# One transfer of 126 rows and one of two rows per slot for the rolled factors of a linear attention, and another order of work at the ends of its groups

## The chip, the core and the metric

The kernel runs on one core of one Trainium2 chip. The metric is the device time of one execution in microseconds. The core has five engines with queues of their own that run in order: TensorE (PE, matmuls, with PEld for its weight loads), VectorE (DVE), ScalarE (ACT), GpSimd (POOL) and SyncE (SP), which here only issues DMA transfers. They meet through semaphores alone.

## The reference

A small vision transformer: a patch embedding, then two layers of attention and feed-forward, each with a residual and a layer norm. The change lies in the attention of the second layer, a delta-rule linear attention over 32 positions with 8 heads. Keys and queries are passed through `_dpfp`: 64 numbers become 128 by relu of both signs, and the features are the products of these 128 with themselves rolled by one and by two, 256 in all. Cut to what matters:

```python
def _dpfp(x):                                   # N_ROLL = 2
    x = jnp.concatenate([jax.nn.relu(x), jax.nn.relu(-x)], axis=-1)
    x = jnp.concatenate([x * jnp.roll(x, i, axis=-1) for i in range(1, N_ROLL + 1)], axis=-1)
    return x / x.sum(-1, keepdims=True)
...
q, k, v, beta = jnp.split(qkvb, [D_HEAD, 2 * D_HEAD, 3 * D_HEAD], axis=-1)
q = _dpfp(q)
k = _dpfp(k)
denom_acc = jnp.cumsum(k, axis=0)
denominator = jnp.einsum('lbhd,lbhd->lbh', denom_acc, q)[..., None]
def step(W, inp):
    qt, kt, vt, bt = inp
    v_old = jnp.einsum('bhd,bhde->bhe', kt, W)
    delta = bt * (vt - v_old)
    W = W + jnp.einsum('bhd,bhe->bhde', kt, delta)
    out = jnp.einsum('bhd,bhde->bhe', qt, W)
    return (W, out)
_, out = jax.lax.scan(step, W0, (q, k, v, beta))
out = SCALE * out / (denominator + EPS)
attn_out = jnp.einsum('lbe,de->lbd', out, W_o)
x = h + attn_out
...
h = layernorm(patch embedding of x)             # 32 images, 36 tokens each, 128 features
h = layernorm(h + _L0_attn_ref(h)); h = layernorm(h + _L0_ffn_ref(h))
h = layernorm(h + _L1_attn_ref(h)); h = layernorm(h + _L1_ffn_ref(h))
```

## The kernel before

The 1152 tokens stand as nine tiles of 128. The second attention walks over three **groups** of three tiles (384 tokens) and, in a group, over 8 heads with two sides each: key (even) and query (odd). One head and side of one group is a **slot**; there are 48, numbered k. A slot goes through five queues:

- PE projects it (`project_features`, L788): 128 weight columns by 384 tokens into PSUM. Columns are ordered by `turns` in `pack`: the 64 features, and the 64 rolled by two.
- ACT writes relu of plus and of minus it side by side into a 128x768 buffer `halves` (`relu_parts`, L1285 and L1286). The two columns where the roll wraps change sign ahead of time (`wrapped`, with `edges_ready`).
- SP copies rows of `halves` into `turned` (L359 to L361, through `load`, L320): partner rows of the products come to lie at the same partition. Three transfers, of 64, 63 and 1 row of 3 KB.
- DVE multiplies `halves` by `turned` (`product`, L1925) into features `featT`, when the slot's semaphore `turned0` to `turned4` has 48 more.
- PE makes a head's Gram blocks of 32 positions from two slots (`gram`, L805), and every four heads the sums for the denominator (`query_sums`, L816, and `query_sums_T`, L824).

Buffers turn in a ring of five, and PE projects three slots ahead. Everything else is written by hand between the slots, in a loop over k on each of PE, ACT and DVE. When a group's Gram blocks are there, DVE scales and masks them (`group_scales`, L1948; `decayed_gram`, L1968 and L1970; `causal_scores`, L1976), turns them (`to_lanes`, L1982), and solves a 16-step elimination (`solve_rows`, L1989 and L1991, 14 pairs of short instructions). It turns the result back (`columns_from_lanes`, L1997; `rows_from_lanes`, L2002). PE joins the two halves of each block of 32 (`couple_halves`, L844, then after a copy by ACT `couple_rows`, L856), and DVE ends that with `couple_halves`, L2008, which posts `solved`. Then for each tile: `solve_all` (PE L876), `delta_of` (ACT L1311), `outputs` (PE L896, DVE L2019 to L2024, ACT L1319 for the later tiles), `outputs_T` (PE L906, ACT L1326), `project` (PE L912, L914), and three DVE steps (`add_projected`, `norm_affine`, `last_norm`). `values` (PE L830) and `scaled_values` (DVE L1960) give the right sides.

Groups 0 and 1 do this inside the slots of the next group; for group 2 it stands after the last slot. There the order of calls is written out line by line on each engine, and a call waits behind all that stands ahead of it. SP has the three 2 MB expert weights (`w1`, `w3`, `w2`) of the last layer behind the slots, each behind a wait: `w1` for the last product, `w3` for the last `solve_all`, `w2` for the last `project`. Their space is that of `turned`, `halves` and the outputs. The last layer's experts start at PE L1086.

## Time and profile before

| what | value |
|---|---|
| three runs | 548.71, 546.07, 547.75 us, median 547.75 |
| the profiled execution | 547.23 us |
| its span, first to last instruction | 545.4 us |
| busy | PE 464.2 us (85%), DVE 361.9 (66%), ACT 210.7 (39%), POOL 59.9 (11%) |
| chain that ended last | PE 48%, DVE 30%, issue 10%, ACT 5%, DMA 2%, SP's queue 2% |
| costliest group of DVE | L1925 x48, 45.5 us busy, 18.6 us idle before them |
| transfers per slot | 192, 189 and 3 KB, 48 of each |
| PE's share of one `solve_all` or `outputs`, 64 matmul instructions | 1.1 us where PE is dense, up to 1.96 us elsewhere |
| first matmul of the last layer's experts | 473.6 us |

The span is what the trace covers; 1.8 us lie around it. The slots run from 252.6 us (first product) to 370.3 us (last one), what follows of group 2 to 437.2 us, and the last layer from there. Busy shares are means over stages with different limits, so the stages are read one by one.

### The profile page before, as it was taken

The page shows a single profiled execution, that of the slowest core. Times are in us where ns is not written, and L with a number is a line of the kernel's source. Part 1 is how long each engine was busy: PE and PEld are TensorE (multiplying, and loading weights), DVE is VectorE, ACT ScalarE, POOL GpSimd, SP SyncE. Part 2 cuts the span into 40 slices and gives each one's busy share as a digit, 9 for nine tenths or more (in the row PEclk, how much of TensorE's full clock was granted, in tenths as well). Part 3 has the DMA queues.
Part 4 walks back from the last instruction along what each step waited for, and adds up shares of the span by engine and source line. Part 5 has one row for each costly group of instructions (what it writes and reads, how often), then busy time and mean ns, then how long its engine had stood idle before and what let it go on. Part 6 is the DMA issues. An engine that isn't in the chain of part 4 may idle for free.

```text
span 545.4 us, 14347 instructions
## 1 busy us (share of the span) xinstructions
PE 464.2 (85%) x5907; PEld 320.7 (59%) x5907; DVE 361.9 (66%) x880; ACT 210.7 (39%) x441; POOL 59.9 (11%) x88
## 2 busy tenths in 40 slices
PE   7989779789979889898978679786578799999996
PEld 3555444347922229695634345564267676799995
DVE  0469997799759997556338958992682547224574
ACT  1136812336585425415444434341033452334410
POOL 0010021104106000020000000010002210100012
PEclk9999998989988999998789889898768989999998
DMA  8999000000020000006666654544000440000001
GB/s 256 429 415 209 2 1 2 0 1 1 2 79 1 0 1 2 1 1 168 164 176 166 183 164 126 141 120 157 2 4 5 158 154 1 1 1 1 2 1 43
DMA packets 14624, 45.56 MB, mean 84 GB/s; under 512 B 3600, under 2 KB 6288, under 8 KB 13664
## 3 DMA queue, kind: packets, MB, share of 16 engines
q1 hardware_dynamic: 14560, 44.65, 26.4%
q8 instruction: 47, 0.77, 0.6%
q14 instruction: 17, 0.14, 0.1%
HBM read 25.17 MB, written 0.59 MB: 47 GB/s over the span
## 4 chain that ended last, share of the span: by engine, by line
PE 48%; DVE 30%; issue 10%; ACT 5%; DMA 2%; SPq 2%; POOL 1%; DVEq 1%; ACTq 0%; POOLq 0%
PE ps L658 6%; PE ps L1086 5%; PE ps L643 5%; PE ps L683 4%; PE ps L788 4%; DVE regA L1925 3%; PE ps L1098 3%; DVE regA L1905 2%; PE ps L1051 2%; DMA regA<-in_patches 2%; SPq L320 2%; PE ps L805 2%; DVE HA L1537 2%; DVE lower L1991 2%; PE ps L950 2%
## 5 line engine op out<-in xcount | busy, mean ns | idle before, releaser
L1925 DVE TENSOR_TENSOR regA<-regW 128x768 f32<-128x768 f32 x48 | 45.5, 955 | 18.6 <-DMA regW<-regW 17.9
L788 PE MATMUL ps<-regW 128*128 128x384 f32 x96 | 45.4, 581 | 2.1 <-DVE hscs L1941 1.3
L1905 DVE COPY_PREDICATED regA<-ball,ps 128x768 f32<-128x768 int32 x45 | 40.6, 1002 | 4.5 <-ACT ball L1259 4.5
L1285 ACT ACTIVATE regW<-ps 128x384 f32<-128x384 f32 x48 | 23.6, 492 | 50.6 <-PE ps L788 34.9
L805 PEld LDWEIGHTS ps<-regA 128*32 128x32 f32 x1152 | 19.0, 117 | 26.1 <-DVE regA L1925 20.0
L2149 DVE TENSOR_TENSOR regA<-ps,regA 128x512 f32<-128x512 f32 x16 | 11.1, 692 | 34.2 <-ACT regA L1422 34.2
L1495 POOL TENSOR_TENSOR rstd<-rstd,mhalf 128x1 f32<-128x1 f32 x36 | 21.1, 585 | 111.2 <-DVE rstd L1837 90.7
L805 PE MATMUL ps<-regA 128*32 128x65 f32 x1152 | 23.1, 233 | 11.9 <-DVE regA L1925 11.8
L723 PE MATMUL ps<-ohs,regA 128*128 128x384 bf16 x96 | 25.9, 354 | 7.7 <-DVE regA L1905 1.4
L683 PE MATMUL ps<-ball,regW 128*128 x256 | 30.8, 280 | 1.0 <-DVE ball L1910 0.6
L1228 ACT ACTIVATE ball<-ps 128x128 f32 x80 | 22.2, 278 | 24.5 <-PE ps L683 15.9
L1086 PE MATMUL ps<-ball,regW 128*128 x256 | 31.1, 275 | 0.5 <-issue 0.5
L683 PEld LDWEIGHTS ps<-ball,regW 128*128 128x128 f32 x256 | 29.8, 191 | 2.5 <-issue 2.4
L1086 PEld LDWEIGHTS ps<-ball,regW 128*128 128x128 f32 x256 | 29.8, 192 | 1.1 <-issue 1.1
L417 PE MATMUL ps<-zb,oneb 128*128 128x512 bf16 x120 | 29.4, 392 | 0.0
L643 PE MATMUL ps<-ball 128*128 128x384 bf16 x162 | 27.5, 326 | 0.0
L788 PEld LDWEIGHTS ps<-regW 128*128 128x128 f32 x96 | 17.4, 214 | 14.1 <-issue 5.4
L1259 ACT ACTIVATE ball<-ball,cst 128x1152 int32<-128x1152 f32 x15 | 18.8, 1254 | 16.9 <-DVE regA L1905 16.9
L1871 DVE COPY regA<-ps 128x128 f32 x64 | 18.7, 291 | 9.2 <-DVE regA L1871 1.8
L1286 ACT ACTIVATE regW<-ps 128x384 f32<-128x384 f32 x48 | 23.4, 488 | 0.0
L643 PEld LDWEIGHTS ps<-ball 128*128 128x128 bf16 x162 | 15.5, 98 | 10.4 <-issue 0.2
L1508 POOL TENSOR_TENSOR HA<-HA,rows 128x128 f32<-128x128 f32 x9 | 5.7, 638 | 142.3 <-PE ps L914 142.3
(322 smaller groups left out, 940.1 us busy)
## 6 DMA issues: line engine op xcount, KB each, us to landing
regW<-regW SPq DMA_DIRECT2D x48, 192.0 KB
regW<-regW SPq DMA_DIRECT2D x48, 189.0 KB
regW<-in_w SPq DMA_DIRECT2D x3, 2048.0 KB, 8.7
regW<-in_wd SPq DMA_DIRECT2D x1, 4096.0 KB, 18.8
regW<-in_wu SPq DMA_DIRECT2D x1, 4096.0 KB, 29.0
regA<-in_tab SPq DMA_DIRECT2D x2, 1024.0 KB, 18.5
regA<-in_patches SPq DMA_DIRECT2D x1, 1296.0 KB, 10.0
regW<-in_qkw SPq DMA_DIRECT2D x1, 1024.0 KB, 5.2
```

The costliest lines, as they stand in the source:

```text
L417: nc.tensor.matmul(ps[:, o:o + 512], oneb[:], zb[:], start=True, stop=True)
L643: last = nc.tensor.matmul(ps[:, 1536 + g * 512:1536 + g * 512 + 384], parts[i][:, t * 128:(t + 1) * 128], perms[t % 4][:, g * 384:(g + 1) ...
L658: last = nc.tensor.matmul(ps[:, o:o + 128], unperm[s_][:, i * 128:(i + 1) * 128], yrows[:, s_, :], start=(s_ == 0), stop=(s_ == NT - 1))
L683: last = nc.tensor.matmul(ps[:, o:o + 128], wt, B[4][:, bass.ds(at[i], 128)], start=True, stop=True)
L723: nc.tensor.matmul(ps[:, o:o + 384], tab_hi[:, w:w + 128], ohs[:, cols_], start=True, stop=False)
L788: post(nc.tensor.matmul(unit_at(n, 0, 384), w_heads[:, i % 2 * NH + i // 2, :], xT[:, a * 128:b * 128], start=True, stop=True), "unit_ps")
L805: last = nc.tensor.matmul(ps[32 * b:32 * b + 32, o:o + 65], f[:, s_, c, 0:32], f[:, s_, c, :], start=(s_ == 0), stop=(s_ == 1))
L1086: last = nc.tensor.matmul(ps[:, o:o + 128], wt, B[4][:, bass.ds(starts[k % 4], 128)], start=True, stop=True)
L1285: nc.scalar.activation(h[:, 0:384], unit_at(n, 0, 384), ACT.Relu).then_inc(S["relu_done"], 1)
L1286: nc.scalar.activation(h[:, 384:768], unit_at(n, 0, 384), ACT.Relu, scale=-1.0).then_inc(S["relu_done"], 1)
L1905: post(nc.vector.copy_predicated(dst, m.unsqueeze(1).to_broadcast([128, 2, 384]), src), "tab_used")
L1925: post(nc.vector.tensor_tensor(featT[:, r % 6, :, :, 0 if side else 33:32 if side else 65], a, b, ALU.mult), "feat_done")
```

## The change

A slot's columns now stand in another order: `turns` lays the features out so that, with the two signs, the partner of nearly every row is its next one. Row p of `turned` takes row p + 1 of `halves` for p = 0 to 125, in one transfer, and rows 126 and 127 take rows 61 and 63 in a second one. The semaphore target falls from 48 to 32 per slot. The sign change covers columns 0 and 64 to 95, in two activations.

`w1` and `w3` both wait for the 18th half of `outputs` (`o_ps` 18), `w2` as before.

The rest is order. At a group's end the coupling of the group before comes in two pieces of 12 blocks (slots 14 and 15) and no longer in three of 8; for group 2 it is done inside the loop. DVE's `query_sums` and `group_scales` come one product later. After the last slot DVE starts the elimination of group 2 ahead of `couple_halves(1)`, and takes the outputs of tiles 3, 4 and 5 between its steps; `causal_scores(2)` comes behind it. PE transposes and projects tiles 3 and 4 ahead of coupling group 2, and projects tile 5 inside it.

```diff
--- before.py
+++ after.py
@@ -356,12 +356,10 @@
                     if k >= RING:
                         sp.wait_ge(S["feat_done"], k - RING + 1)
                     sp.wait_ge(S["relu_done"], 2 * k + 2)
-                    load(dst[HD:2 * HD, :], src[0:HD, :], name)
-                    load(dst[0:HD - 1, :], src[1:HD, :], name)
-                    load(dst[HD - 1:HD, :], src[2 * HD - 2:2 * HD - 1, :], name)
-                sp.wait_ge(S["feat_done"], SLOTS)
+                    load(dst[0:126, :], src[1:127, :], name)
+                    load(dst[126:128, :], src[61:64:2, :], name)
+                sp.wait_ge(S["o_ps"], 2 * NT)
                 load(w1, A["w1"], "in_ffn2")
-                sp.wait_ge(S["e_ps"], NT)
                 load(w3, A["w3"], "in_ffn2")
                 sp.wait_ge(S["y_ps"], NT)
                 load(w2, A["w2"], "in_ffn2")
@@ -963,7 +961,7 @@
                     elif k == 4:
                         outputs_T(c)
 
-            pe.wait_ge(S["edges_ready"], 1)
+            pe.wait_ge(S["edges_ready"], 2)
             project_features(0)
             unsort(0, 7)
             project_features(1)
@@ -999,16 +997,13 @@
                 output_step(g, i)
                 if g == 2 and i < 3:
                     couple_rows(0, 8 * i, 8 * i + 8)
-                if g == 1 and i >= 13:
-                    couple_halves(0, 8 * (i - 13), 8 * (i - 13) + 8)
-                if g == 2 and i >= 14:
-                    couple_halves(1, 8 * (i - 14), 8 * (i - 14) + 8)
+                if g and i >= 14:
+                    couple_halves(g - 1, 12 * (i - 14), 12 * (i - 14) + 12)
             query_sums(2, 1)
-            couple_halves(1, 16, 24)
             gram(2, NH - 1)
+            query_sums_T(2, 1)
+            couple_rows(1, 0, 8)
             outputs_T(2)
-            couple_rows(1, 0, 8)
-            query_sums_T(2, 1)
             couple_rows(1, 8, 16)
             values(2, 0)
             couple_rows(1, 16, 24)
@@ -1019,18 +1014,18 @@
             outputs(3)
             solve_all(5)
             outputs(4)
+            outputs(5)
             outputs_T(3)
-            outputs(5)
-            couple_halves(2, 0, 12)
             project(3)
-            couple_halves(2, 12, 24)
             outputs_T(4)
             project(4)
+            couple_halves(2, 0, 12)
+            outputs_T(5)
+            couple_halves(2, 12, 24)
+            project(5)
             couple_rows(2, 0, 12)
-            outputs_T(5)
             couple_rows(2, 12, 24)
             solve_all(6)
-            project(5)
             solve_all(7)
             outputs(6)
             solve_all(8)
@@ -1267,8 +1262,8 @@
             rows_out(0)
             post(nc.scalar.activation(HB[:, 0:NT, :], HB[:, 0:NT, :], ACT.Copy, scale=2.0), "twice_ready")
             act.wait_ge(S["in_heads"], 16)
-            wrapped = w_heads[:, :, 2 * HD - 2:2 * HD]
-            nc.scalar.activation(wrapped, wrapped, ACT.Copy, scale=-1.0).then_inc(S["edges_ready"], 1)
+            for c in (slice(0, 1), slice(64, 96)):
+                nc.scalar.activation(w_heads[:, :, c], w_heads[:, :, c], ACT.Copy, scale=-1.0).then_inc(S["edges_ready"], 1)
             if stop == 3:
                 return
 
@@ -1370,8 +1365,8 @@
                     outputs_T(c)
                 if g == 1 and i == 15:
                     copy_pairs(0)
+            copy_pairs(1)
             copy_sums(2, 1)
-            copy_pairs(1)
             copy_gram(2, NH - 1)
             outputs_T(2)
             delta_of(3)
@@ -1380,10 +1375,10 @@
             scale_outputs(3)
             outputs_T(3)
             scale_outputs(4)
-            copy_pairs(2)
             outputs_T(4)
             scale_outputs(5)
             outputs_T(5)
+            copy_pairs(2)
             delta_of(6)
             delta_of(7)
             scale_outputs(6)
@@ -1916,7 +1911,7 @@
             def product(k):
 
                 r, side = divmod(k, 2)
-                dve.wait_ge(S[f"turned{k % RING}"], 48 * (k // RING + 1))
+                dve.wait_ge(S[f"turned{k % RING}"], 32 * (k // RING + 1))
                 if r >= 6:
                     dve.wait_ge(S["gram_ps"], r - 5)
                     if side == 0:
@@ -2045,12 +2040,11 @@
             own(nc.vector.memset(inverse_rows, 0.0))
             for g in range(3):
                 for i in range(2 * NH):
-                    if g and i == 0:
-                        query_sums(g - 1, 1)
                     if i == 10:
                         query_sums(g, 0)
                     product(g * 2 * NH + i)
-                    if g and i == 0:
+                    if g and i == 1:
+                        query_sums(g - 1, 1)
                         group_scales(g - 1)
                     if g == 2 and i == 2:
                         couple_halves(0)
@@ -2079,33 +2073,34 @@
                             add_projected(c - 1)
                         if c and k == 1:
                             norm_affine(c - 1)
-            couple_halves(1)
             query_sums(2, 1)
             group_scales(2)
             decayed_gram(2)
             to_lanes(2)
-            solve_rows(1, 5)
+            solve_rows(1, 3)
+            couple_halves(1)
             scaled_values(2, 0)
             scaled_values(2, 1)
+            solve_rows(3, 5)
+            add_projected(2)
             solve_rows(5, 8)
-            add_projected(2)
-            causal_scores(2)
+            outputs(3)
+            norm_affine(2)
             solve_rows(8, 10)
-            norm_affine(2)
+            outputs(4)
+            last_norm(2)
             solve_rows(10, 12)
-            last_norm(2)
-            outputs(3)
+            outputs(5)
             solve_rows(12, 15)
             columns_from_lanes(2)
             rows_from_lanes(2)
-            outputs(4)
-            outputs(5)
-            couple_halves(2)
+            causal_scores(2)
             add_projected(3)
             add_projected(4)
             norm_affine(3)
             add_projected(5)
             norm_affine(4)
+            couple_halves(2)
             last_norm(3)
             norm_affine(5)
             outputs(6)
@@ -2211,7 +2206,7 @@
     o["tab"] = tab.transpose(1, 3, 0, 2).reshape(E0, -1)
     w = a["L1_attn_W_qkvb"].reshape(NH, 3 * HD + 1, 128)
     q = np.arange(HD)
-    turns = np.concatenate([q, np.roll(q, -2)])
+    turns = np.concatenate([q[-1:], q[1:], q[0::2], q[:1], q[1:-1:2]])
     o["qkw"] = np.concatenate([w[:, i * HD + turns].reshape(NH * 2 * HD, 128) for i in range(2)], axis=0).T
     o["vbw"] = np.concatenate([w[:, 2 * HD:3 * HD].reshape(NH * HD, 128), w[:, 3 * HD]], axis=0).T
     o["wo"] = a["L1_attn_W_o"].T.reshape(4, 128, 128).transpose(1, 0, 2).reshape(128, -1)
```

SP at the start of the slots. `regW` holds `halves` and `turned`, and the last figure is the columns in fp32. Before:

```order
L320 DMA regW<-in_qkw 128x2048
L320 DMA regW<-regW 64x768
L320 DMA regW<-regW 63x768
L320 DMA regW<-regW 1x16x48
L320 DMA regW<-regW 64x768
L320 DMA regW<-regW 63x768
L320 DMA regW<-regW 1x16x48
```

After:

```order
L320 DMA regW<-in_qkw 128x2048
L320 DMA regW<-regW 126x768
L320 DMA regW<-regW 2x768
L320 DMA regW<-regW 126x768
L320 DMA regW<-regW 2x768
```

Three transfers of a slot have become two.

PE from the end of the slots to the coupling of group 1. L805 is a Gram step, L896 `outputs(2)`, L844 `couple_halves(1)`, L816 and L824 `query_sums(2, 1)` and its transposes, L906 `outputs_T(2)`, L856 `couple_rows(1)`, L830 `values(2, 0)`. Before:

```order
L844 MATMUL ps<-ball 32x16 x32
L805 MATMUL ps<-regA 32x65 x24
L896 MATMUL ps<-rk,ball 32x65 x32
L844 MATMUL ps<-ball 32x16 x32
L816 MATMUL ps<-regA 32x384 x8
L844 MATMUL ps<-ball 32x16 x32
L805 MATMUL ps<-regA 32x65 x24
L906 MATMUL ps<-cst,regW 128x128 x4
L856 MATMUL ps<-ball 32x16 x32
L824 MATMUL ps<-cst,regW 128x128 x3
L856 MATMUL ps<-ball 32x16 x32
L830 MATMUL ps<-vbw,regW 128x512 x2
```

After, two line numbers lower (L842 for L844, L854 for L856):

```order
L842 MATMUL ps<-ball 32x16 x48
L803 MATMUL ps<-regA 32x65 x24
L894 MATMUL ps<-rk,ball 32x65 x32
L842 MATMUL ps<-ball 32x16 x48
L814 MATMUL ps<-regA 32x384 x8
L803 MATMUL ps<-regA 32x65 x24
L822 MATMUL ps<-cst,regW 128x128 x3
L854 MATMUL ps<-ball 32x16 x32
L904 MATMUL ps<-cst,regW 128x128 x4
L854 MATMUL ps<-ball 32x16 x32
L828 MATMUL ps<-vbw,regW 128x512 x2
```

The coupling's first part now ends ahead of the query sums, and the transposed sums (L822) stand ahead of the rows' coupling.

DVE after the last outputs in the loop. L2008 is `couple_halves(1)`, L1941 and L1948 are the query sums and `group_scales(2)`, L1968 and L1970 `decayed_gram(2)`, L1982 `to_lanes(2)`, L1989 and L1991 the elimination. Before:

```order
L2008 SCALAR_TENSOR_TENSOR ball<-ps,ball 128x24x16
L1941 TENSOR_SCALAR hscs<-ps 128x3x4
L1948 RECIPROCAL hscs<-regW 128x3x8
L1951 TENSOR_TENSOR hscs<-hscs,beta 128x3x8
L1952 TENSOR_TENSOR hscs<-hscs 128x3x8
L1968 TENSOR_TENSOR ball<-regW,hscs 128x768
L1970 TENSOR_TENSOR gk<-ball,cst 128x768
L1982 STREAM_TRANSPOSE lower<-gk 128x1024
L1989 TENSOR_TENSOR k<-lower 128x28
L1991 TENSOR_TENSOR lower<-lower,k 128x2x14
L1989 TENSOR_TENSOR k<-lower 128x52
```

After, five lines lower:

```order
L1936 TENSOR_SCALAR hscs<-ps 128x3x4
L1943 RECIPROCAL hscs<-regW 128x3x8
L1946 TENSOR_TENSOR hscs<-hscs,beta 128x3x8
L1947 TENSOR_TENSOR hscs<-hscs 128x3x8
L1963 TENSOR_TENSOR ball<-regW,hscs 128x768
L1965 TENSOR_TENSOR gk<-ball,cst 128x768
L1977 STREAM_TRANSPOSE lower<-gk 128x1024
L1984 TENSOR_TENSOR k<-lower 128x28
L1986 TENSOR_TENSOR lower<-lower,k 128x2x14
L1984 TENSOR_TENSOR k<-lower 128x52
L1986 TENSOR_TENSOR lower<-lower,k 128x2x2x13
L2003 SCALAR_TENSOR_TENSOR ball<-ps,ball 128x24x16
```

`couple_halves(1)` (now L2003) has moved behind seven instructions of group 2 and two steps of its elimination.

PE at the coupling of group 2. L896 is `outputs(4)` or `outputs(5)`, L844 `couple_halves(2)`, L912 and L914 a `project`, L906 an `outputs_T`, L856 `couple_rows(2)`. Before:

```order
L896 MATMUL ps<-regW,ball 32x65 x32
L906 MATMUL ps<-cst,regW 128x128 x4
L896 MATMUL ps<-regW,ball 32x65 x32
L844 MATMUL ps<-regW,ball 32x16 x48
L912 MATMUL ps<-HA,cst 128x128
L914 MATMUL ps<-wo,key 128x128 x4
L844 MATMUL ps<-regW,ball 32x16 x48
L906 MATMUL ps<-cst,regW 128x128 x4
L912 MATMUL ps<-HA,cst 128x128
L914 MATMUL ps<-wo,regW 128x128 x4
L856 MATMUL ps<-ball 32x16 x48
L906 MATMUL ps<-cst,regW 128x128 x4
L856 MATMUL ps<-ball 32x16 x48
```

After:

```order
L894 MATMUL ps<-regW,ball 32x65 x64
L904 MATMUL ps<-cst,regW 128x128 x4
L910 MATMUL ps<-HA,cst 128x128
L912 MATMUL ps<-wo,key 128x128 x4
L904 MATMUL ps<-cst,regW 128x128 x4
L910 MATMUL ps<-HA,cst 128x128
L912 MATMUL ps<-wo,regW 128x128 x4
L842 MATMUL ps<-regW,ball 32x16 x48
L904 MATMUL ps<-cst,regW 128x128 x4
L842 MATMUL ps<-regW,ball 32x16 x48
L910 MATMUL ps<-HA,cst 128x128
L912 MATMUL ps<-wo,regW 128x128 x4
L854 MATMUL ps<-ball 32x16 x96
```

One projection stands in the coupling now, where two stood.

## Rows read from the trace of the kernel before

**Rows 1.** Windows by stage: us, busy by engine (instructions), PE clock, DMA share, GB/s.

```profile
252.60:286.40 33.80, 27.79 (x419) 16.61 (x418) 15.24 (x18) 16.17 (x40) 0.00 (x0) 0.80 0.64 173
286.40:320.90 34.50, 25.08 (x521) 14.05 (x520) 31.62 (x60) 15.24 (x38) 0.00 (x0) 0.95 0.64 178
...
407.90:418.80 10.90, 9.61 (x412) 8.67 (x412) 1.41 (x9) 5.08 (x19) 0.45 (x1) 0.78 0.02 5
418.80:437.20 18.40, 14.43 (x443) 12.68 (x444) 11.94 (x55) 7.81 (x23) 6.36 (x13) 1.00 0.34 118
```

**Rows 2.** Chain of waits in group 0: start, us, what; one slot's transfers.

```profile
272.84 0.58 SPq L320
...
273.48 0.76 SPq L320
...
274.29 0.53 SPq L320
...
274.93 0.65 SPq L320
```

**Rows 3.** Timeline, slots 9 and 15: relu and product; last column idle before, releaser.

```profile
266.11 0.48 ACT L1286 ACTIVATE regW<-ps 128x384 f32<-128x384 f32 x1
...
270.67 0.96 DVE L1925 TENSOR_TENSOR regA<-regW 128x768 f32<-128x768 f32 x1 [2.09 <-DMA regW<-regW]
...
275.44 0.48 ACT L1286 ACTIVATE regW<-ps 128x384 f32<-128x384 f32 x1
...
285.73 0.96 DVE L1925 TENSOR_TENSOR regA<-regW 128x768 f32<-128x768 f32 x1 [3.15 <-DMA regW<-regW]
```

**Rows 4.** Waits in 252.6 to 286.4: total us, times, longest.

```profile
PEld ps L805 <- DVE regA L1925: 7.1, 4, 3.1
```

**Rows 5.** DMA packets in 255 to 288.

```profile
DMA packets 2648, 5.70 MB, mean 173 GB/s; under 512 B 823, under 2 KB 823, under 8 KB 2643
```

**Rows 6.** Timeline at the end of group 1: PE and DVE.

```profile
319.32 0.91 PE L788 MATMUL ps<-regW 128*128 128x384 f32 x2
...
328.34 0.17 DVE L1941 TENSOR_SCALAR hscs<-ps 128x12 f32<-128x12 f32 x1 [7.23 <-PE ps L824]
```

**Rows 7.** Timeline of DVE from the last product on.

```profile
369.30 0.96 DVE L1925 TENSOR_TENSOR regA<-regW 128x768 f32<-128x768 f32 x1
...
385.93 0.56 DVE L2008 SCALAR_TENSOR_TENSOR ball<-ps,ball 128x384 f32<-128x384 f32 x1 [13.93 <-PE ps L856]
...
392.00 0.21 DVE L1991 TENSOR_TENSOR lower<-lower,k 128x52 f32<-128x52 f32 x1
...
406.79 1.04 DVE L2002 STREAM_TRANSPOSE ball<-lower 128x512 f32<-128x512 f32 x1
```

**Rows 8.** Chain of waits after the slots: PE's stalls and the values.

```profile
375.08 3.69 issue
...
381.31 3.71 PE ps L830 x4
...
425.74 1.43 issue
```

**Rows 9.** Chain of waits at the coupling of group 2.

```profile
409.40 0.73 PE ps L912 x2
410.13 1.71 PE ps L914 x8
...
413.11 0.60 PE ps L906 x4
...
413.73 0.61 ACT regW L1326
...
418.26 0.57 DVE regW L2008
```

**Rows 10.** Timeline of SP, and the issue's row of the page.

```profile
370.29 67.27 SPq L320 DMA_DIRECT2D regW<-in_w  x3
...
regW<-in_w SPq DMA_DIRECT2D x3, 2048.0 KB, 8.7
```

## The prediction

> **What bounds the kernel now.** I first read the windows by stage, then the chain of waits and the timeline inside each stage. The profiled execution took 547.2 us, of which the span is 545.4 us, against a median of 547.75 for the runs; all sums below are made against 547.2. The work that the change touches runs from 252.6 to 437.2 us, and three different things bound it.
>
> In group 0 nobody is full: DVE is busy 15.2 of 33.8 us, PE 27.8 at a granted clock of 0.80 [rows 1]. The chain of waits passes SP's queue there. One slot's three issues take 0.58, 0.76 and 0.53 us, and the next slot's first starts 2.09 us after this one's [rows 2]. How far SP falls behind stands in the timeline. Slot 9's relu ends at 266.59, and its product starts at 270.67, 4.1 us later: that is three issues and a landing. Slot 15's relu ends at 275.92, but its product starts at 285.73, 9.8 us later [rows 3]. So a queue of slots has formed before SP. PE in turn waits 7.1 us for products before its Gram steps [rows 4].
>
> In group 1 DVE is busy 31.6 of 34.5 us [rows 1]: the transfers have landed before DVE asks, and a quicker one gives nothing. At its end DVE stands idle 7.23 us until PE has the transposed query sums [rows 6].
>
> After the last product, which ends at 370.26, PE and DVE take turns, each idle while the other works. DVE waits 13.93 us for the coupling of group 1. Only at 386.49 does it start group 2's scales and its elimination, which ends with the last transpose at 407.83 [rows 7]. Then PE couples group 2 until 418.26 [rows 9], and the last outputs and projections take until 437.2 [rows 1]. These pieces are 15.7, 21.9, 11.0 and 18.4 us.
>
> **The change part by part.**
>
> *Two transfers for three.* No row has an issue of 126 or of two rows. The nearest are the 64 rows at 0.58 to 0.65 and the 63 rows at 0.76 us for the larger, and the single row at 0.53 or again the 0.76 for the smaller [rows 2]. With 0.15 us of gaps a slot costs SP 1.26 to 1.67 us where it cost 2.09. I take 1.5, between the ends, as neither row is closer. PE and ACT hand out a slot every 2 us on the mean of group 0 (relu 9 ends at 266.59, relu 15 at 275.92: 9.3 us for six is 1.6 in the dense part) [rows 3]. So at 1.5 no queue forms, and relu to product falls from up to 9.8 to about 3.5 us. What PE waited for products, 7.1 us [rows 4], then mostly goes, but not all of it: PE's own work, 27.8 of 33.8 us, is the next limit. It leaves at most 6.0. I take 4.5 us, bounds 0 (SP's pace was not what fed PE) and 6.0.
>
> The packets show who carries the rows. In 255 to 288 us there were 2643 packets under 8 KB, 823 of them small [rows 5]. The 1820 large ones are 14.3 slots of 127 rows, and 57 small ones go with a slot. That is 16 for the data of the single row, and 41 for completions. By the Trainium skill (DMA: Bandwidth & Descriptors, "Why a DMA increments its semaphore by 16 and not by 1") a copy uses the largest number of engines up to 16 that divides its slowest dimension: 16, 9 and 16 here, so 41 completions, and the trace agrees. By that rule the first nine engines now carry 4 + 7 = 11 rows a slot, and after the change fourteen engines carry 9, two of them 10, so that the wire gains only a tenth while SP gains a quarter. The sum by it would take 3.5 us instead of 4.5 for this part.
>
> *End of groups 0 and 1.* The coupling starts at slot 14 and no longer at 13, so one projection (0.84 us in the chain, 0.91 in the timeline [rows 6]) stands ahead of PE's wait for DVE. The product that DVE now does ahead of the sums fills its idle time, but the chain there is PE's, so it gives nothing by itself. I take 1.0 us, bounds 0 and 2.
>
> *Last product to coupling of group 1, 15.7 us.* PE stalls 3.69 us here, at 375.08, with nothing that the profile shows to wait for [rows 8]. SP had issued the 2 MB load of `w1` at 370.29, and such a load takes 8.7 us to land [rows 10]. The page lists instruction fetches as DMA queues of their own, so code and weights share the engines, and this is the longest such stall in the stage. The second, 1.43 us at 425.74, stands behind the issue of `w3`. The change takes both loads away from here. The four value matmuls take 3.71 us [rows 8], and with PE less idle ahead of them I count 1.0 less. 15.7 - 3.7 - 1.0 = 11.0, a gain of 4.7. If the stall has another cause, it stays: 1.0.
>
> *Coupling to the end of the elimination, 21.9 us.* DVE's work from 386.49 to 392.21 (scales, mask, first transpose, two steps) now lies in the time when it waited: 5.7 us gone. It needs the Gram copy of the last product, about 3.5 us behind it, and its 5.7 us end at 9.2 of the 11.0, so they are covered with 1.8 to spare. `causal_scores`, a pass of 768 columns like a product's 0.96 us [rows 7], goes behind. Added are the outputs of tiles 4 and 5, four pairs of short DVE instructions, 0.9 us. New are DVE's waits for PE at `outputs` 3, 4 and 5. From the coupling PE needs its project and values (2.4 us), three `solve_all` and three `outputs` at 1.1 to 1.96 us each (the table ahead), and ACT's copies between. That is 10 to 14 us; DVE comes to its last `outputs` after 12. I take 1.1 us of waits, bounds 0 and 4. Sum: 21.9 - 5.7 - 1.0 + 0.9 + 1.1 = 17.2, a gain of 4.7.
>
> *Coupling of group 2, 11.0 us.* The projection of tile 3 (0.73 + 1.71) and the transposes of tile 4 (0.60) leave the chain, and ACT's copy for it (0.61) no longer stands between PE's steps [rows 9]; tile 5's projection takes the place of tile 4's. 11.0 - 2.4 - 0.6 - 0.6 = 7.4. DVE has now 6.6 us of its own ahead of its last step (scores, three `add_projected` of 1.0, two `norm_affine` of 1.3) and waits for the projection of tile 5, so 7.7. A gain of 3.3, bounds 2 and 4.
>
> *Last outputs, 18.4 us.* Tile 5's projection, 1.4 us, is gone from between the solves, and the stall of 1.43 us may go [rows 8]. But PE is busy 14.4 of 18.4 us at full clock [rows 1], and `w1` and `w3` now come together beside the last tiles. I take 1.2 us, bounds -2 and 2.8.
>
> *The rest.* The two sign activations run 13 us before the first projection and cost nothing. The expert weights, 8.7 us each one behind the other, are there some 26 us after the 18th output at the latest [rows 10]. That output ends about 430, so at 456, and the experts start at 473.6.
>
> Sum: 4.5 + 1.0 + 4.7 + 4.7 + 3.3 + 1.2 = 19.4, and 547.2 - 19.4 = 527.8; I say 528.
>
> **The rivals.**
>
> *The transfers give nothing.* The wire, not SP, set the pace: a slot still needs 2 us, or the two-row issue costs over 1.3. For it speaks the DMA share of 0.64 in both windows [rows 1]; against it that relu to product is 4.1 us without a queue. All but the 4.5 us comes: 532.
>
> *PE can't keep up after the slots.* Its clock was 0.78 while it coupled [rows 1], the stall was code and not the load, and DVE's new waits are long. Then 3.7, 3 and 1.2 us of the gain stay away: 536.
>
> *The 126 rows go over few engines.* This one ends slower. A large packet occupies its engine about 0.18 us (share 0.64 of 16 engines for 33.8 us, over some 1900 rows). If the copy ran on 7 engines, 18 rows each would take 3.2 us a slot and 18 more of queueing behind them, against the 2.2 to 2.6 us that a slot takes now; beyond 14 rows an engine the wire bounds all groups. 48 slots at 3.5 us are 168 where they took 118, less 14 for the rest: 583. By the rule above it is 14 engines, which speaks against it.
>
> *The order brings a new wait for the old one.* DVE's elimination is held by PE at each of three outputs and the gain of that part and the next is lost, the loads at the end hold up code: 542.
>
> **How the numbers follow.** The forecast has 0.63 with its own range of 521 to 534. The transfers without effect have 0.10, PE too slow 0.16, a new wait 0.07, few engines 0.04. The range to 8 in 10 is 519 to 539. About 0.5%, 2.7 us, is what a measurement of this kernel can tell from no change. Faster by more: 0.93. Within it: 0.03, from the edge of the new wait. Slower: 0.04.
>
> **What would show it.** Right: SP's slot pitch near 1.5 us, relu to product of slot 15 under 5 us and PE's wait for products in group 0 under 3 us. The last product comes 5 to 6 us earlier. No PE stall over 1.5 us after it, the DVE wait before L2003 under 3 us instead of 13.93, the last transpose about 28 us behind the last product instead of 37.6, and the coupling of group 2 under 8.5 us. Wrong: a slot pitch over 1.9 us; a DVE wait of more than 2 us at an `outputs` inside the elimination; a stall as long as the old one although no load is in flight; waits for the expert weights in the last layer.

## The result and the profile after

The changed kernel takes 532.08 us (median of four runs, 531.71 to 535.76), the kernel before beside it 548.23. The ratio is 0.972 with a 95% interval of 0.965 to 0.978. A second measurement against the kernel before gave 0.975 (0.968 to 0.981). The gain is so some 14 to 16 us, where the forecast said 20. The profiled execution took 535.76 us and was the slowest of its four; the profiled one of the second measurement took 535.08. Both are set here against the 547.23 us of the profiled execution before, piece by piece. Every piece runs between two instructions that can be found in the timeline of DVE or PE.

| piece, us | before | forecast | after | after, second |
|---|---|---|---|---|
| first product to product 15 | 32.9 | | 28.0 | 27.6 |
| first product to product 18 | 40.0 | | 36.9 | 37.3 |
| first product to end of the last | 117.4 | 111.9 | 114.8 | 116.6 |
| last product to coupling of group 1 | 15.7 | 11.0 | 14.1 | 13.1 |
| coupling to last transpose | 21.9 | 17.2 | 16.3 | 16.3 |
| coupling of group 2 | 11.0 | 7.7 | 9.7 | 10.4 |
| last outputs and projections | 18.4 | 17.2 | 18.2 | 17.6 |

The windows by stage of the changed kernel, where [rows 1] has those of before (columns as there). The first is group 0 from its first product to product 15. The others are the four pieces behind the last product.

```profile
254.34:282.31 27.97, 24.59 (x412) 15.59 (x416) 14.37 (x17) 15.23 (x39) 0.00 (x0) 0.82 0.61 200
...
369.20:383.30 14.10, 13.45 (x437) 9.70 (x428) 7.20 (x19) 2.02 (x5) 0.36 (x1) 0.72 0.02 5
383.29:399.55 16.26, 11.47 (x415) 9.15 (x413) 14.89 (x53) 8.16 (x32) 2.01 (x4) 1.00 0.01 3
399.55:409.22 9.67, 7.40 (x398) 6.64 (x398) 5.90 (x23) 1.13 (x3) 3.62 (x7) 0.75 0.02 5
409.22:427.36 18.14, 14.96 (x433) 13.41 (x434) 7.44 (x34) 7.81 (x23) 2.78 (x6) 0.85 0.36 124
```

In group 0 the DMA engines moved 200 GB/s where [rows 1] has 173, at nearly the same share. DVE is busy 14.89 of the 16.26 us of the elimination, so it bounds that piece now. In the two pieces around it PE bounds, at a granted clock of 0.72 and 0.75, that is between its 1.2 and its 2.4 GHz.

Slot 15 in the timeline, as in [rows 3] (relu, product, idle time before it and its releaser), the issues of SP around slot 12, and the waits for transfers and for products from 254.3 to 286:

```profile
276.95 0.48 ACT L1281 ACTIVATE regW<-ps 128x384 f32<-128x384 f32 x1
...
282.31 0.96 DVE L1920 TENSOR_TENSOR regA<-regW 128x768 f32<-128x768 f32 x1 [0.90 <-DMA regW<-regW]
...
271.91 1.53 SPq L320 DMA_DIRECT2D regW<-regW  x2
...
273.48 1.68 SPq L320 DMA_DIRECT2D regW<-regW  x2
...
DVE regA L1920 <- DMA regW<-regW: 13.8, 13, 3.5
...
PEld ps L803 <- DVE regA L1920: 5.3, 5, 2.6
```

From relu to product slot 15 now takes 4.9 us, where it took 9.8. Each of the two SP rows begins with the two-row transfer of a slot: 1.57 us from one to the next is the slot pitch where slots stand back to back, 2.09 before [rows 2]. DVE waits 13.8 us for transfers in this stretch, where the kernel before shows 17.9. PE still waits 5.3 us for products before its Gram steps, 7.1 before [rows 4].

The gain of 4.9 us at product 15 is 3.1 at product 18. The timeline at the end of group 0, first PE, then DVE:

```profile
283.04 0.91 PE L786 MATMUL ps<-regW 128*128 128x384 f32 x2
283.88 0.89 PE L803 MATMUL ps<-regA 128*32 128x65 f32 x48
284.70 0.55 PE L822 MATMUL ps<-cst,regW 128*128 128x128 f32 x3
286.68 0.91 PE L786 MATMUL ps<-regW 128*128 128x384 f32 x2 [1.44 <-DVE hscs L1936]
287.43 2.74 PE L828 MATMUL ps<-vbw,regW 128*128 128x512 f32 x6
...
284.49 2.05 DVE L1920 TENSOR_TENSOR regA<-regW 128x768 f32<-128x768 f32 x2 [1.22 <-DMA regW<-regW]
286.46 0.17 DVE L1936 TENSOR_SCALAR hscs<-ps 128x12 f32<-128x12 f32 x1
...
289.41 0.69 DVE L1955 TENSOR_TENSOR attw<-ps,hscs 128x512 f32<-128x512 f32 x1 [2.14 <-PE ps L828]
```

PE has the transposed sums (L822) at 285.25. DVE takes them (L1936) only at 286.46, for it now does two products first, the second on rows that have just landed. PE waits 1.44 us for DVE, and DVE then 2.14 us for PE's values. At this place the kernel before has a wait of 0.26 us for the sums; the second execution of the changed kernel has 1.80.

Behind the last product the chain of waits reads (start, us, what):

```profile
366.50 2.16 issue
...
371.68 0.65 issue
...
372.99 2.72 PE ps L814 x16
375.71 1.30 PE ps L803 x48
377.01 0.52 PE ps L822 x3
...
377.55 0.17 DVE hscs L1936
...
383.04 0.22 DVE lower L1986
```

PE stalls twice with nothing to wait for, though no weights are in flight. The first stall ends 0.5 us before the last product does (369.15), and the kernel before has one of 1.26 us in its place. Then the query sums (L814), which took 1.54 us before, take 2.8, at the lower clock. DVE gets them at 377.55 after a wait of 5.54 us, and its 5.7 us up to the second elimination step follow.

### The profile page after: what moved, and what is told of

Read it like the earlier page. It is cut to its first block, busy times and chain, and to the rows that moved or that the text cites. A ratio compares the mean times of both kernels' runs of the same rounds, so it can differ in the third digit from the quotient of the medians.

```text
span 533.9 us, 14293 instructions
## 1 busy us (share of the span) xinstructions
PE 459.5 (86%) x5899; PEld 318.4 (60%) x5907; DVE 362.1 (68%) x880; ACT 210.5 (39%) x442; POOL 60.1 (11%) x88
## 4 chain that ended last, share of the span: by engine, by line
PE 45%; DVE 32%; issue 10%; ACT 5%; DMA 4%; POOL 1%; SPq 1%; DVEq 1%; ACTq 0%; POOLq 0%
PE ps L656 6%; PE ps L1081 5%; PE ps L641 5%; DVE regA L1920 4%; PE ps L681 4%; PE ps L1093 3%; DVE regA L1900 2%; PE ps L786 2%; DMA regW<-regW 2%; DVE lower L1986 2%; DMA regA<-in_patches 2%; DVE HA L1532 2%; DVE k L1984 2%; PE ps L1046 2%; PE ps L948 2%
## 5 line engine op out<-in xcount | busy, mean ns | idle before, releaser
L803 PEld LDWEIGHTS ps<-regA 128*32 128x32 f32 x1152 | 19.7, 119 | 23.2 <-DVE regA L1920 17.4
L803 PE MATMUL ps<-regA 128*32 128x65 f32 x1152 | 24.0, 237 | 11.1 <-DVE regA L1920 8.9
L1081 PE MATMUL ps<-ball,regW 128*128 x256 | 31.1, 275 | 0.5 <-issue 0.5
L1081 PEld LDWEIGHTS ps<-ball,regW 128*128 128x128 f32 x256 | 29.8, 192 | 1.1 <-issue 1.1
L415 PE MATMUL ps<-zb,oneb 128*128 128x512 bf16 x116 | 27.3, 379 | 0.2
L641 PEld LDWEIGHTS ps<-ball 128*128 128x128 bf16 x162 | 15.5, 98 | 10.4 <-issue 0.2
L1457 POOL TENSOR_TENSOR rstd<-rstd,mhalf 108x4 f32<-108x4 f32 (+3 forms) x12 | 11.2, 933 | 89.7 <-DVE rstd L1525 89.7
```

The source lines that it names most:

```text
L415: nc.tensor.matmul(ps[:, o:o + 512], oneb[:], zb[:], start=True, stop=True)
L641: last = nc.tensor.matmul(ps[:, 1536 + g * 512:1536 + g * 512 + 384], parts[i][:, t * 128:(t + 1) * 128], perms[t % 4][:, g * 384:(g + 1) ...
L803: last = nc.tensor.matmul(ps[32 * b:32 * b + 32, o:o + 65], f[:, s_, c, 0:32], f[:, s_, c, :], start=(s_ == 0), stop=(s_ == 1))
L1081: last = nc.tensor.matmul(ps[:, o:o + 128], wt, B[4][:, bass.ds(starts[k % 4], 128)], start=True, stop=True)
```

## The experiments

All ratios are against the kernel before on the same chip, with 95% intervals. For a half of a per cent, single runs say little: executions of one kernel scatter by 3 to 10 us. So each experiment is read twice, by its ratio and by its pieces in the profile.

**The transfers alone.** The kernel before with the new row order and the two transfers, the order of work as it was (the part of the edit at the transfers is shown).

```diff
-                    load(dst[HD:2 * HD, :], src[0:HD, :], name)
-                    load(dst[0:HD - 1, :], src[1:HD, :], name)
-                    load(dst[HD - 1:HD, :], src[2 * HD - 2:2 * HD - 1, :], name)
+                    load(dst[0:126, :], src[1:127, :], name)
+                    load(dst[126:128, :], src[61:64:2, :], name)
```

> The kernel before with only the new row order, its two transfers and the sign change; every order of work and the weight loads as before. Theory (SP's queue fed group 0): product 15 comes 28 us behind product 0 instead of 32.9, so 4.5 to 5 us there, nothing in groups 1 and 2, and most of it reaches the end: about 543 us. Rival (PE and the boundary behind group 0 take it back, since DVE and PE wait for each other there): 2 to 3 us, about 545.

Ratio 0.994 (0.990 to 0.998), 3.1 us. Product 15 comes at 27.8 us behind the first, product 18 at 35.5, the last product's end at 114.0: 3.4 us earlier than before. The piece behind it stays at 15.7. In this one execution the coupling of group 2 took 13.2 us at a granted clock of 0.56, where the kernel before has 11.0 at 0.77, with the same work in it. The expectation's theory is met at product 15; the whole gain is nearer to its rival's 2 to 3 us.

**The order alone.** The changed kernel with the old rows and three transfers.

> The kernel after, but with the old row order and the three transfers of 64, 63 and 1 rows. Theory (the two halves of the change add up, the order is worth about 11 us): about 536 to 537 us, product 15 again 33 us behind product 0, and everything behind the last product as in the kernel after. Rival (the order needs the quick transfers, since the products now stand ahead of the sums): over 539 us.

Ratio 0.983 (0.977 to 0.990), 9.1 us. Product 15 comes at 30.2, product 18 at 40.0 and the last product's end at 117.7: the new order alone gains nothing up to there. All its gain lies behind: 14.2, 16.3, 9.3 and 18.9 us, as in the changed kernel. The two parts together make 12.2 us, and 14 to 16 were measured; within the intervals they add up. But the median of 541.06 us is over the 539 that the expectation gave to its rival, that the order needs the quick transfers, so a part of that size isn't excluded.

That product 15 comes at 30.2 and not at 32.9, though the order changes nothing in group 0, goes with PE's clock. Here are the windows of group 0 in the kernel before and, from 252 to 285, in this run:

```profile
252.83:285.73 32.90, 26.95 (x417) 16.61 (x418) 14.37 (x17) 16.12 (x40) 0.00 (x0) 0.80 0.63 172
```

```profile
252.00:285.00 33.00, 24.03 (x424) 13.63 (x423) 16.74 (x19) 16.53 (x41) 0.00 (x0) 0.95 0.65 179
```

So the transfers have to be compared at one clock. From first product to product 15, in all traces but that of the cut at 125 rows:

| form | at 0.80 to 0.84, us | at 0.93 to 0.96, us |
|---|---|---|
| three transfers | 32.9, 32.9, 31.1 | 30.2 |
| two transfers | 28.0, 27.6, 27.8, 28.2, 28.6, 28.1, 28.4 | 25.2 |

The 31.1 is the cut at 112 rows below. The two transfers gain some 5 us at either clock (27.6 to 28.6 against 32.9, 25.2 against 30.2), and the higher clock goes with some 2.7. The right column has one execution each.

**SP's issues or the rows on an engine.** The transfer of 126 rows cut in two in two ways: at 112 rows, and at 125.

```diff
-                    load(dst[0:126, :], src[1:127, :], name)
+                    load(dst[0:112, :], src[1:113, :], name)
+                    load(dst[112:126, :], src[113:127, :], name)
```

The semaphore's target goes back to 48 in both.

> The changed kernel with its transfer of 126 rows cut in two, of 112 and 14 rows, so three issues a slot (112, 14, 2). By the divisor rule these go over 16, 14 and 2 engines: the fullest engine carries 7 + 1 + 1 = 9 rows as now it carries 9 or 10, and 32 completions come instead of 16. If SP's issues set the pace of group 0, it falls back towards the three transfers of the old order: slot pitch 2.0 us instead of 1.57, product 15 at 30 us behind the first instead of 28, the time 2 to 3 us longer. If the rows of the fullest engine set it, nothing changes: pitch above 1.57 only on SP, product 15 at 28, ratio to the kernel before 0.97.

> The changed kernel with its transfer of 126 rows cut in two, of 125 and 1 rows (125, 1, 2). By the divisor rule 125 rows go over 5 engines, 25 rows each; at 0.12 to 0.18 us a row that is 3 to 4.5 us a slot, so the wire sets the pace of all 48 slots: 145 to 216 us where they take 115, and the kernel ends at 562 to 633 us. It is the priced rival of few engines made real. If rows are dealt evenly over the 16 engines whatever their number, only the third issue is felt, as in the cut of 112 and 14: 532 to 536 us.

With 112, 14 and 2 rows the ratio is 0.979 (0.973 to 0.986), by the ratios 2.6 us slower than the changed kernel measured beside it, though the intervals overlap. The last product's end is at 120.3 instead of 116.6. Its chain of waits in group 0 goes through SP, slot after slot:

```profile
278.95 0.61 SPq L320
279.62 0.02 SPq L358
279.67 0.55 SPq L320
280.26 0.80 SPq L320
281.11 0.61 SPq L320
```

The pitch is 281.11 - 278.95 = 2.16 us, and product 15 comes at 31.1. By the divisor rule cited below, the rows on the fullest engine had stayed at nine or ten; SP's third issue brought the queue back.

With 125, 1 and 2 rows there are three issues too, but the ratio is 1.065 (1.057 to 1.074), and the time 587.14 us. Product 15 comes at 50.1, the last product's end at 170.6. The window of this kernel from first product to product 15, its waits in it, and its DMA queue from 255 to 305:

```profile
254.92:304.97 50.05, 29.16 (x416) 17.57 (x416) 14.46 (x16) 16.13 (x39) 0.00 (x0) 0.73 0.33 120
...
DVE regA L1921 <- DMA regW<-regW: 33.4, 14, 3.5
...
q1 hardware_dynamic: 2559, 5.96, 32.8%
```

The DMA share is 0.33, and 5 engines of 16 are 0.31: this fits five that are full and others that are nearly idle. 50.05 us for 15 slots are 3.34 a slot, and for 25 rows on each of five engines 0.13 us a row. By the Trainium skill (DMA: Bandwidth & Descriptors, "Why a DMA increments its semaphore by 16 and not by 1"), the number of engines is the largest up to 16 that divides the slowest dimension; for 125 that is 5, and the share of this trace agrees. Against the cut at 112 rows, with as many issues, this costs 47 us.

**The loads of the weights.** First the kernel before with its loads of `w1` and `w3` moved behind the last outputs, and nothing else; then the changed kernel with these loads put back.

```diff
-                sp.wait_ge(S["feat_done"], SLOTS)
+                sp.wait_ge(S["o_ps"], 2 * NT)
                 load(w1, A["w1"], "in_ffn2")
-                sp.wait_ge(S["e_ps"], NT)
                 load(w3, A["w3"], "in_ffn2")
```

> The kernel before with one edit alone: the loads of w1 and w3 wait until the 18 outputs of the attention layer have been computed, as in the changed kernel. Theory of the prediction: the stall of 3.69 us behind the last product was the load in PE's way, so it goes, last product to coupling of group 1 falls from 15.7 to 12, and the time falls by some 3.5 us, to about 544.5 (ratio 0.993). Rival: the stall belongs to PE's code, not to the load. Then a stall of 3 to 4 us stays in that piece, it stays at 15.7 and the ratio is 1.00. A third case: the loads now land on the last outputs and the time rises by 1 to 3 us.

> The kernel after with w1 loaded behind the last product and w3 behind the last solve, as before. Theory (the 2 MB load held PE's code back and made the stall of 3.69 us): the stall comes back behind the last product, and the time is 2 to 3 us longer, about 535. Rival (PE's code comes no faster in dense stretches, load or not; the kernel after has stalls of 2.16, 1.42 and 1.58 us with no load in flight): no change, 532.

Moved out of the kernel before: ratio 0.994 (0.991 to 0.998), 3.1 us. Last product to coupling of group 1 falls from 15.7 to 12.8, at a clock of 0.87 where the kernel before has 0.78. The stall of [rows 8] stood between two parts of one group of matmuls. Here are these parts in the kernel before, and then the same place with the load moved away (chains of waits):

```profile
374.77 0.32 PE ps L856 x25
...
378.77 0.73 PE ps L856 x39
```

```profile
377.06 0.32 PE ps L855 x25
377.37 1.49 issue
378.87 0.51 PE ps L855 x39
```

The stall is still there, behind the same 25th matmul, but it is 1.49 us and not 3.69. In the run of the transfers alone, where the load is in flight again, it is 3.96 at this place. So the load's share was 2.2 us, and 1.5 belong to something else.

Put back into the changed kernel: ratio 0.971 (0.963 to 0.979), no difference from 0.972 and 0.975. The stalls at L803 and L842 are 1.87 and 0.93 us there, with the load in flight beside the second. The new order has no stall that the load makes long; why, the packets below show. Its coupling of group 2 took 11.6 us at a clock of 0.76, with a stall of 1.74 us in it and no load in flight, where the changed kernel has 9.7 and 10.4.

**What the rest of the stalls is.** The changed kernel with 64 small matmuls and their weight loads more, 128 instructions, in an early stage where PE runs spare products anyway.

```diff
                 for _ in range(n):
                     nc.tensor.matmul(ps[:, 3584:4096], oneb[:], zb[:], start=True, stop=True)
+                if n == 14:
+                    for _ in range(64):
+                        nc.tensor.matmul(ps[0:32, 3584:3600], oneb[:, 0:32], zb[:, 0:16], start=True, stop=True)
```

> The changed kernel with 64 more small matmuls (and their weight loads, so 128 instructions, half of a 16 KB piece of code) into a spare bank, at the first routing, 105 us into the span, where PE runs spare products anyway. Nothing of the attention layer is touched. What is in dispute is the stalls of PE with nothing to wait for behind the last products: 2.16 us before product 47's end and 0.65 behind it in one execution, 1.60 and 0.65 in the other, always at L894 and L803. Theory: they are waits for PE's code, one piece each, so they belong to a place in the code. Then all of them move by about half the distance between two (1.8 us), to other lines, and the size of the last product to coupling piece (14.1 and 13.1 us) changes by 1 us or more either way, the total by 2 us at most. Rival: they belong to what PE executes there (a matmul behind DVE's write, a busy bank). Then they stay at L894 and L803 with 1.6 to 2.2 and 0.65 us. Total 532 to 536, ratio to the kernel before 0.97 to 0.98.

Stalls of PE in the timeline, with their length in brackets: first the changed kernel (second execution), then the one with 128 instructions more. Its lines have numbers higher by 3, so L845 is L842, L857 is L854, L897 is L894 and L907 is L904.

```profile
368.34 0.22 PE L803 MATMUL ps<-regA 128*32 128x65 f32 x1 [1.60 <-issue]
372.00 0.67 PE L842 MATMUL ps<-ball 32*32 32x16 f32 x34 [0.65 <-issue]
392.04 1.11 PE L894 MATMUL ps<-regW,ball 32*32 32x65 f32 x61 [1.60 <-issue]
402.73 0.62 PE L842 MATMUL ps<-regW,ball 32*32 32x16 f32 x31 [1.71 <-issue]
```

```profile
367.17 0.21 PE L897 MATMUL ps<-rk,ball 32*32 32x65 f32 x1 [1.65 <-issue]
375.13 0.53 PE L857 MATMUL ps<-ball 32*32 32x16 f32 x42 [0.90 <-issue]
387.32 2.03 PE L897 MATMUL ps<-regW,ball 32*32 32x65 f32 x125 [1.77 <-issue]
390.78 0.38 PE L907 MATMUL ps<-cst,regW 128*128 128x128 f32 x2 [1.06 <-issue]
406.41 0.76 PE L857 MATMUL ps<-ball 32*32 32x16 f32 x41 [2.77 <-issue]
```

In the first execution of the changed kernel, in the one with the loads put back and in the two with the sums moved (below), the stalls stand before the same L803, L842 and L894 instructions (one of them has no stall at the last), though the times around them differ by some us. With 128 instructions more none of these places has a stall, and others have. They belong to a place in the code, not to what PE does there: PE waits for its instructions. The pieces differ too: last product to coupling 12.1 us instead of 14.1 and 13.1, at a clock of 0.86 where those have 0.72 and 0.77, and coupling of group 2 12.2 instead of 9.7 and 10.4, with the stall of 2.77 in it.

Counting settles it. Take PE's instructions of a trace in order of their starts (matmuls, weight loads and those of its sequencer). In each of the thirteen traces the stalls of 0.6 us or more before a matmul and with no releaser, from the first product on, stand whole multiples of 256 instructions apart, within one. In both executions of the changed kernel those behind the slots are numbers 7097, 7353, 8634, 9146 and 10169. With 128 instructions more they are 7361, 7873, 8641, 8897, 9666 and 10433: the same multiples, 8 further since the other two traces lack 8 records, and other code stands at them.

The ratio is 0.967 (0.962 to 0.972), not told apart from the changed kernel's.

The DMA queues show the code coming. Here is the instruction queue of the kernel before from 366.5 to 384, and then all packets from 371.6 to 376.2, a stretch that ends in the stall (packets, MB, share):

```profile
q8 instruction: 5, 0.08, 1.9%
...
DMA packets 95, 1.56 MB, mean 338 GB/s; under 512 B 0, under 2 KB 0, under 8 KB 0
...
q1 hardware_dynamic: 95, 1.56, 84.5%
```

Five packets of code in 17.5 us are one of 16 KB every 3.5 us, but in the 4.6 us while `w1` fills the engines to 84.5% none begins. The packets and the crossings of 256 instructions, side by side, at the place of the stall of 3.69 us (us from the span's start):

| kernel | `w1` in flight | PE crosses | next packet begins | PE crosses again | stall before it |
|---|---|---|---|---|---|
| before | yes | 372.75 | 376.49 | 378.77 | 3.69 |
| the transfers alone | yes | 370.38 | 374.32 | 376.67 | 3.96 |
| before, loads moved away | no | 375.04 | 376.19 | 378.87 | 1.49 |
| changed, loads put back | yes | 373.26 | 377.08 | 379.52 | 0.22 |
| changed | no | 372.33 | 373.58 | 377.66 | none |

Without the load a packet begins 1.2 us behind the crossing, with it 3.7 to 3.9 us, and where PE stood waiting it went on 2.3 to 2.7 us behind the packet's begin. So even without a load PE gets its next 256 instructions no sooner than some 3.5 to 3.8 us behind a crossing, and if it is done with the last ones earlier, it stalls. In the old order it had needed 2.3 us for those behind 372.75. In the new order the query sums at the low clock stand among them, and they take 5.3 us (372.33 to 377.66). That is why the load that is put back costs almost nothing: its packet is as late, but PE comes for it just when it is there.

By the Trainium skill (Runtime: NRT & Kernel Launch, "Instruction fetch mechanics") an engine's code comes in blocks of 16 KiB, or 256 instructions, over a DMA queue of its own, and the cost of crossing a block is mostly hidden. The trace agrees with the size. It doesn't agree that the cost is hidden here: in dense code of small matmuls several crossings cost PE 1.3 to 2.8 us each, and the measurement decides.

**The wait at the end of the groups.** The changed kernel with DVE's query sums between the first and the second product of a group; it ran twice.

```diff
+                    if g and i == 1:
+                        query_sums(g - 1, 1)
                     product(g * 2 * NH + i)
                     if g and i == 1:
-                        query_sums(g - 1, 1)
                         group_scales(g - 1)
```

> The kernel after with DVE's query sums of the group before between the first and the second product of a group instead of behind the second. Theory (in the kernel after PE stood 1.44 us for them at 286.7, since DVE waited for the second product's rows): DVE takes the sums at about 285.3 instead of 286.5, the values follow, and 1.0 to 1.3 us reach the end: about 531. Rival (DVE is full in groups 1 and what is won is lost in its queue): no change.

> The changed kernel with the query sums between the first and the second product of a group, measured beside the two others and again beside the kernel before. Its last product came 4.9 us earlier than in the changed kernel, but its coupling of group 2 took 12.2 us and not 9.7, with PE at 1.2 GHz all through it. If the clock there is what the busier PE of its slots pays for, both come again: last product at 109 to 111 us behind the first, the piece at 11.5 us or more, ratio 0.966 to 0.970. If that was chance, the piece comes back at 10 and the ratio is 0.963.

Ratios 0.967 (0.960 to 0.975) and 0.972 (0.969 to 0.976). From product 15 to product 18 it takes 8.0 and 7.6 us, where the changed kernel takes 8.9 and 9.7. PE's wait for DVE in the timeline of the first of the two:

```profile
282.00 0.91 PE L786 MATMUL ps<-regW 128*128 128x384 f32 x2 [0.26 <-DVE hscs L1936]
```

So the wait of 1.44 us is 0.26, in the second execution and in the run below too. The last product's end comes at 109.9 and 112.8 us instead of 114.8 and 116.6, but of the first, 2.7 us stand already at product 15 (25.2 us, clock 0.93), ahead of the edit; and the run below, with the same edit, has 114.0. At the end of group 1 no trace but that of the cut at 125 rows has such a wait, and from product 31 to 34 the same new order takes 11.7 to 14.1 us in different runs and the old one 12.6 to 14.5, so nothing can be read there. The ratios don't tell the edit from no change. My expectation that PE pays for this with its clock fell with the second execution. The coupling of group 2, here of the first and then of the second (windows):

```profile
393.82:406.02 12.20, 11.48 (x408) 10.52 (x408) 5.89 (x24) 2.78 (x11) 3.66 (x7) 0.50 0.01 4
```

```profile
394.76:405.29 10.53, 8.18 (x401) 7.40 (x399) 5.90 (x24) 1.57 (x5) 3.63 (x7) 0.69 0.02 5
```

The same instructions keep PE busy for 11.48 us at a clock of 0.50 and for 8.18 at 0.69; at 0.50 it shows no stall, and the whole piece is 1.7 us longer.

**A projection moved out of the coupling.** The same kernel with tile 5's projection behind the first solve of group 2, on PE (shown) and on DVE.

```diff
             couple_halves(2, 12, 24)
-            project(5)
             couple_rows(2, 0, 12)
             couple_rows(2, 12, 24)
             solve_all(6)
+            project(5)
```

> The changed kernel with two edits: the query sums between the first and the second product of a group (as in the run of that edit alone), and the projection of tile 5, on PE and DVE, behind the first solve of group 2 instead of ahead of its coupling, where it stood in the kernel before. Theory: project(5) is 2.44 us at the low clock (0.73 and 1.71) on the chain through the coupling of group 2, and PE has holes of 0.6 to 1 us behind the solves in which it fits. So the coupling of group 2 is 2.0 to 2.4 us shorter and the last outputs 1 to 1.5 longer, 1 us faster than with the first edit alone, ratio 0.966 where it had 0.967. Rival: PE bounds both pieces and the sum doesn't change, 0.968; or DVE's addition of tile 5 between the solve and the outputs costs 1 us, 0.970.

Ratio 0.969 (0.965 to 0.974). The coupling of group 2 took 11.9 us and the last outputs 20.1, 32.0 together, where the two runs without this edit had 29.8 and 28.4. The clock was 0.50 in the coupling again. Against the run with the same clock there, the coupling is only 0.3 us shorter, though PE is busy 9.6 us in it and no longer 11.5, and the last outputs are 2.5 longer. So the theory fell. The rival's unchanged sum isn't what this execution shows either, and the ratio fits all three forecasts, so what bounds the two pieces together stays open. Neither this nor the moved sums makes a version that measures faster than the changed kernel.

## Why the prediction was right, and where it was off

The time lies in the range and the direction was right. Of the signs named ahead, the slot pitch (1.57 us), relu to product of slot 15 (4.9) and the wait before L2003 (0.03) came. The others did not. PE waited 5.3 us for products and not under 3, the last product came 2.6 and 0.8 us earlier and not 5 to 6, a stall of 2.16 and 1.60 us stood near it, the last transpose came 30.4 and 29.4 us behind it for about 28, and the coupling of group 2 took over 8.5. The wait of 13.93 us shrank to one of 5.54, one step earlier, before L1936. In the profiled executions the pieces differ from the forecast by these terms.

*Two transfers.* The step held, though PE's wait for products, from which the gain was to come, fell by only 1.8 us; how the rest of the 4.9 divides is not shown. SP's issues took 0.81 us for 126 rows, where 0.58 to 0.76 was the bound, and 0.62 for the two rows. Pitch 1.57 against 1.5. The gain at product 15 was 4.9 us in the whole kernel and 5.1 in the transfers alone, forecast 4.5. The cut at 112 rows shows the reason: a third issue takes 3.1 to 3.5 of it back with the fullest engine's rows unchanged. What the ratio shows of it, 3.1 us (0.9 to 5.5), is less, for some of the lead is lost on the way to the last product.

*Ends of groups 0 and 1: the term failed in its sign.* I took a gain of 1.0 with bounds 0 and 2 since "the product that DVE now does ahead of the sums fills its idle time". At the end of group 0 it was not idle time: DVE waited there for the rows of product 17, and behind it stood the sums for which PE waited. From product 15 to 18 this lost 1.8 and 2.6 us in the two executions, and the sums put between the products brought 0.9 to 2.1 of it back. The kernel with 128 instructions more has the changed order and a wait of only 0.26 us there, with 8.2 us from product 15 to 18: how much is lost differs between executions. What the end of group 1 did is lost in the scatter. I named a wait that takes the place of one removed among the rivals, but looked for it inside the elimination.

*Last product to coupling of group 1: mis-sized, 11.0 against 14.1 and 13.1.* Two steps are off. The stall of 3.69 us was credited to the load in full. The load's share was 2.2; 1.5 are the code's. In the new order the crossing just ahead of the last product's end cost 2.16 and 1.60 us at L803, for 1.26 before, and one of 0.65 at L842 follows. And DVE's 5.7 us should start 3.5 us behind the last product and end with 1.8 to spare. They started 8.4 behind it, at 377.55 (7.4 in the second execution), and set the end. PE came to that point late: by the stall of 2.16, and at a clock of 0.72 (0.77 in the second), where the piece had 0.78 before and 0.87 with the load moved; L814 took 2.8 us for 1.54. In the traces of the new order the piece follows this clock: 12.1 us at 0.86, 13.1 and 13.2 at 0.77, 14.1 to 14.6 at 0.67 to 0.72. The kernel with 125 rows is an exception made by chance. PE waits for slots there, its code runs ahead (the longest stall is 0.11 us), and this piece takes 9.3.

*Coupling to last transpose: right, 16.3 against 17.2.* DVE's waits at the outputs, for which I took 1.1 us, didn't come; it waited for nothing in this piece. All three traces of the old order have 21.9, all traces of the new one 16.3, but for 17.05 with 128 instructions more, where stalls of 1.77 and 1.06 stood in it.

*Coupling of group 2: mis-sized, 7.7 against 9.7 and 10.4.* The work that leaves it did leave it: PE is busy 7.4 and 8.0 us in it, 9.6 before. The sum counted no crossing of code, and 1.42 and 1.71 us were there; and its matmuls ran at clocks of 0.75 and 0.69. Over the ten traces of the new order the piece takes 9.3 to 12.2 us, over the three of the old one 10.9 to 13.2, so the gain of this term lies within what clock and stalls do to it.

*Last outputs: 17.2 against 18.2 and 17.6.* I let the stall of 1.43 us go with the load of `w3`. It came as 1.58 before `w1` and `w3` were issued, at 416.25 for 420.4: it is the crossing at number 10169, and the second execution has 1.43 there.

From the forecast of 528 to the 535.8 of the first profile: slots 2.9, first piece 3.1, elimination -0.9, coupling 2.0, last outputs 1.0, together 8.1; the start and the end outside the change cancel. The three other executions beside it were 3.4 to 4.1 us faster. How much of the clock's part is the order's own and how much is chance can't be settled. In the coupling of group 2 it was 0.50 and 0.69 in two executions of one kernel, as far apart as between kernels.

## What to carry to other kernels

Count a copy's issues, and the divisors of its rows: 126 rows in one issue beat 64 and 63 in two because SP was the queue, and 125 rows lost 47 us against the same number of issues at 112. Before a stall with no releaser is credited to a load, count: if the stalls stand whole multiples of 256 instructions apart, they are code, and only what the load adds will go. Compare pieces of two profiles at the same granted clock. When DVE's order is changed to fill idle time, ask what the filling instruction itself waits for, for the one behind it that releases PE inherits that wait.

## What the runs showed of the hardware that I had not expected

- PE waits for its own code in dense stretches of small matmuls. A packet of 16 KB, 256 instructions, comes about every 3.5 us there: it begins some 1.2 us behind a crossing, and PE goes on 2.3 to 2.7 us later. Some crossings cost 1.3 to 2.8 us. 128 instructions added 260 us earlier move every such stall to other code.
- A 2 MB load over all 16 engines (84.5% of them) holds such a packet back by some 2.6 us. That made a stall of 1.5 us 3.7 and 4.0 us long, and cost 0.2 us where PE took longer over the 256 instructions before.
- The 400 or so matmuls of the coupling of group 2 kept PE busy for 6.8 us at a granted clock of 1.00, 7.4 at 0.75 and 11.5 at 0.50, in runs of the same order.
- A granted clock of 0.93 to 0.96 in group 0 where others have 0.80 to 0.82 went with a product 15 some 2.7 us earlier, with two transfers a slot as with three (one execution each).
- A copy of 125 rows fits 5 of 16 DMA engines kept busy (share 0.33), at an estimated 0.13 us for a row of 3 KB (3.34 us over 25 rows). I had taken 0.18 a row from the share of the kernel before.
